# An LSTM and a GRU in lockstep: every product as four column tiles, and the recurrence in plain f32

**Profile.** One profiled execution on the slowest core, in us unless ns is written; L12 is line 12 of the kernel. 1 busy time (PEld: TensorE's weight loads), 2 busy tenths in 40 slices (PEclk: granted clock), 3 DMA queues, 4 the chain that ended last, 5 costly groups with the idle time before them and its releaser, 6 DMA issues.

```text
span 85.7 us, 2842 instructions
## 1 busy us (share of the span) xinstructions
PE 79.8 (93%) x1072; PEld 73.7 (86%) x1074; DVE 54.6 (64%) x315; ACT 44.3 (52%) x209; POOL 10.6 (12%) x30
## 2 busy tenths in 40 slices
PE   5798999999999999999999999999999998999930
PEld 2157989999999999999999999999999998977510
DVE  0432477477777877777787778777777787764330
ACT  1530465467566646664666466646664646462300
POOL 5960301010101010101010101010101010100000
PEclk9999999999999999999999999999999999999998
DMA  0899400000000000000001000100010001000101
GB/s 0 217 268 185 105 0 0 8 0 4 0 11 0 10 21 8 0 25 6 8 0 31 11 0 0 31 8 0 0 31 8 4 0 38 0 0 5 30 0 31
DMA packets 4417, 2.36 MB, mean 28 GB/s; under 512 B 1252, under 2 KB 4100, under 8 KB 4404
## 3 DMA queue, kind: packets, MB, share of 16 engines
q1 hardware_dynamic: 3732, 1.97, 10.0%
q0 software_dynamic: 96, 0.20, 0.8%
q10 hardware_dynamic: 576, 0.02, 0.4%
HBM read 1.66 MB, written 0.52 MB: 25 GB/s over the span
## 4 chain that ended last, share of the span: by engine, by line
PE 83%; DMA 7%; DVE 3%; SPq 1%; ACT 1%; issue 1%
PE lstm_ps L466 29%; PE rh_ps L466 27%; PE z_ps L466 12%; DMA Wh_raw<-in_L_cond_Wh_dram 7%; PE idle_ps L490 6%; PE y_ps L466 3%; PE y_ps L629 2%; PE z_ps L473 2%; PE y_ps L554 1%; SPq L204 1%; ACT hh L323 1%; DVE G L353 1%; DVE Pz L353 1%; SPq L205 0%; DVE RH L353 0%
## 5 line engine op out<-in xcount | busy, mean ns | idle before, releaser
L466 PE MATMUL lstm_ps<-H_part,Wh_part 128*128 128x32 f16 x620 | 20.5, 177 | 0.0
L466 PEld LDWEIGHTS lstm_ps<-H_part,Wh_part 128*128 128x128 bf16 x620 | 19.7, 96 | 0.5 <-issue 0.3
L490 PE MATMUL idle_ps<-busy 128*128 128x320 bf16 (+1 forms) x45 | 15.2, 368 | 0.0
L466 PE MATMUL rh_ps<-X,gW 128*128 128x64 f32 x64 | 13.9, 300 | 0.1
L353 DVE SCALAR_TENSOR_TENSOR vu<-gates 128x64 f32<-128x64 f32 x32 | 7.3, 228 | 9.6 <-ACT gates L307 9.0
L256 POOL TENSOR_TENSOR X<-X,H 128x64 f32<-128x64 f32 x16 | 5.2, 327 | 61.6 <-PE rh_ps L466 35.0
L307 ACT ACTIVATE gates<-lstm_ps 128x128 f32<-128x128 f32 x32 | 8.9, 277 | 7.2 <-PE lstm_ps L466 5.5
L466 PE MATMUL rh_ps<-G,gU 128*128 128x32 f32 x62 | 12.1, 277 | 0.2
L466 PE MATMUL z_ps<-G,gU 128*128 128x32 f32 x62 | 11.6, 269 | 0.0
L323 ACT ACTIVATE hh<-rh_ps 128x32 f32<-128x32 f32 x32 | 6.3, 197 | 10.1 <-PE rh_ps L466 10.1
L466 PE MATMUL lstm_ps<-X,Wx_s 128*128 128x128 f32 x56 | 11.4, 308 | 0.0
(11 more groups left out here) (74 smaller groups left out, 113.8 us busy)
## 6 DMA issues: line engine op xcount, KB each, us to landing
out_dram<-y_rows SPq DMA_DIRECT2D x8, 64.0 KB
x_rows<-in_x_dram SPq DMA_DIRECT2D x4, 112.0 KB, 4.6
Wx_raw<-in_L_cond_Wx_dram SPq DMA_DIRECT2D x1, 256.0 KB, 3.2
Wh_raw<-in_L_cond_Wh_dram SPq DMA_DIRECT2D x1, 256.0 KB, 5.9
x_rows<-in_x_dram SPq DMA_DIRECT2D x1, 64.0 KB
gU_raw<-in_L_cond_U_r_dram POOLq DMA_DIRECT2D x1, 64.0 KB, 3.6
gU_raw<-in_L_cond_U_z_dram POOLq DMA_DIRECT2D x1, 64.0 KB, 4.0
gU_raw<-in_L_cond_U_dram POOLq DMA_DIRECT2D x1, 64.0 KB, 4.7
```

The costliest lines, as they stand in the source:

```text
L466: return nc.tensor.matmul(out_, lhsT, rhs, start=False, stop=False, skip_group_check=True)
L490: return nc.tensor.matmul(bank_[:, 0:cols], busy[:, :].to_broadcast([P, P]), busy[:, :].to_broadcast([P, cols]), start=True, stop=True, sk ...
```

**Old kernel.**

| | before |
|---|---|
| median of 3 runs | 87.07 us (86.85 to 87.84) |
| span of the profiled execution | 85.7 us |
| PE busy | 79.8 us (93%), 1072 instructions |
| PEld (weight loads) busy | 73.7 us (86%), 1074 instructions |
| DVE busy | 54.6 us (64%), 315 instructions |
| ACT busy | 44.3 us (52%), 209 instructions |
| POOL busy | 10.6 us (12%), 30 instructions |
| granted TensorE clock | 0.9 or more of full in every slice but the last |
| steady slots, 22.5 to 60 us | PE busy 37.5 of 37.5 us, granted clock 1.00 |
| chain that ended last | PE 83%, DMA 7%, DVE 3% of the span |

**Computes.**

```python
# LSTM over x, h0 = cond, c0 = 0
a = x[:, t] @ Wx + b + h @ Wh              # 128 -> 4 x 128
i, f, o = sigmoid(a[:, :H]), sigmoid(a[:, H:2*H]), sigmoid(a[:, 2*H:3*H])
g = tanh(a[:, 3*H:])
c = f * c + i * g
h = o * tanh(c)
x = x + hs                                 # first residual
# GRU over the new x, h0 = 0, vz = cond @ C_z + b_z, and so on
z = sigmoid(x[:, t] @ W_z + h @ U_z + vz)
r = sigmoid(x[:, t] @ W_r + h @ U_r + vr)
hh = tanh(x[:, t] @ W + (r * h) @ U + vh)
h = (1 - z) * h + z * hh
x = x + hs                                 # second residual, the output
```

**Modification.** Each product, transpose and matmul of zeros is issued as four, one for each 32 stationary columns, which write to the 32 partitions of the output that answer to them. The LSTM recurrence is one f32 product per gate: the bf16 parts of Wh and the f16 parts of h are gone, with the ScalarE, VectorE and GpSimd operations that made them. The matmul of zeros at the end of slots 2 to 30 is gone.

```diff
+    STRIP = 32
...
-    FILL = 320
...
             dve.wait_ge(wh_in, 16)
             for c, e, scale in SCALED:
-                nc.vector.tensor_scalar(Wh_part[:, 0, c:e], Wh_raw[:, c:e], scale, None, ALU.mult).then_inc(wh_step, 1)
-            for j, (c, e, scale) in enumerate(SCALED):
-                dve.wait_ge(wh_step, j + 1)
-                stt(Wh_left[:, c:e], Wh_raw[:, c:e], scale, Wh_part[:, 0, c:e],
-                    ALU.mult, ALU.subtract).then_inc(wh_left_ready, 1)
+                nc.vector.tensor_scalar(Wh_s[:, c:e], Wh_raw[:, c:e], scale, None, ALU.mult).then_inc(wh_ready, 1)
...
                     dve.wait_ge(th_ready, t + 1)
-                    stt(H_part[:, b_, 0, :], gates[:, b_, 2 * N:3 * N], 1.0, th[:, b_, :],
-                        ALU.add, ALU.mult).then_inc(h_hi_ready, 1)
                     stt(H[:, hc:hc + N], gates[:, b_, 2 * N:3 * N], 1.0, th[:, b_, :],
                         ALU.add, ALU.mult).then_inc(h_ready, 1)
...
-                if t < T - 1:
-
-                    dve.wait_ge(h_ready, t + 1)
-                    nc.vector.tensor_tensor(H_part[:, b_, 1, :], H[:, hc:hc + N], H_part[:, b_, 0, :],
-                                            ALU.subtract).then_inc(h_lo_ready, 1)
...
             def mm(out_, lhsT, rhs):
 
-                return nc.tensor.matmul(out_, lhsT, rhs, start=False, stop=False, skip_group_check=True)
+                for c in range(0, P, STRIP):
+                    last = nc.tensor.matmul(out_[c:c + STRIP], lhsT[:, c:c + STRIP], rhs, start=False, stop=False,
+                                            skip_group_check=True)
+                return last
+
+            def mm_first(out_, lhsT, rhs, stop=True):
+
+                for c in range(0, P, STRIP):
+                    last = nc.tensor.matmul(out_[c:c + STRIP], lhsT[:, c:c + STRIP], rhs, start=True, stop=stop,
+                                            skip_group_check=True)
+                return last
...
-                return nc.tensor.matmul(bank_[:, 0:cols], busy[:, :].to_broadcast([P, P]),
-                                        busy[:, :].to_broadcast([P, cols]),
-                                        start=True, stop=True, skip_group_check=True)
+                return mm_first(bank_[:, 0:cols], busy[:, :].to_broadcast([P, P]), busy[:, :].to_broadcast([P, cols]))
...
-            def recurrent(t, g, part, hpart):
-
-                return mm(gate_cols(t // TG, g)[:, t % TG, :], Wh_part[:, part, g * P:(g + 1) * P],
-                          H_part[:, (t - 1) % 2, hpart, :])
+            def recurrent(t, g):
+
+                hc = (t - 1) % TG * N
+                return mm(gate_cols(t // TG, g)[:, t % TG, :], Wh_s[:, g * P:(g + 1) * P], H[:, hc:hc + N])
...
-                    pe.wait_ge(h_hi_ready, t)
+                    pe.wait_ge(h_ready, t)
                     for gate in range(NG):
-                        for part in range(3):
-                            recurrent(t, gate, part, 0)
-                    pe.wait_ge(h_lo_ready, t)
-                    for gate in range(NG):
-                        for part in range(2):
-                            last = recurrent(t, gate, part, 1)
+                        last = recurrent(t, gate)
                     last.then_inc(lstm_pre, 1)
...
-                if 2 <= t < T - 1:
-                    keep_busy(1, FILL)
                 if t >= T - 1:
                     keep_busy(2)
```

More of the change, by code:

```diff
@@ L6 @@
 BF16 = mybir.dt.bfloat16
-F16 = mybir.dt.float16
 ALU = mybir.AluOpType
@@ L68, in lstm_then_gru_residual @@
         Wx_s = sb("Wx_s", [P, NG * P])
-        Wh_part = sb("Wh_part", [P, 3, NG * P], BF16)
-        Wh_left = sb("Wh_left", [P, NG * P])
+        Wh_s = sb("Wh_s", [P, NG * P])
         gW_raw = sb("gW_raw", [P, 3, P])
@@ L85, in lstm_then_gru_residual @@
         H = sb("H", [P, TG * N])
-        H_part = sb("H_part", [P, 2, 2, N], F16)
         X1 = sb("X1", [P, TG * N])
@@ L133, in lstm_then_gru_residual @@
         wx_ready = sem("wx_ready")
-        wh_step = sem("wh_step")
-        wh_left_ready = sem("wh_left_ready")
         wh_ready = sem("wh_ready")
@@ L144, in lstm_then_gru_residual @@
         c_ready = sem("c_ready")
-        h_hi_ready = sem("h_hi_ready")
         h_ready = sem("h_ready")
-        h_lo_ready = sem("h_lo_ready")
         g_ready = sem("g_ready")
@@ L236, in _ @@
                                         ALU.mult).then_inc(b_ready, 1)
-            pool.wait_ge(wh_step, 4)
-            nc.gpsimd.tensor_tensor(Wh_part[:, 2, 2 * P:], Wh_left[:, 2 * P:], Wh_part[:, 1, 2 * P:],
-                                    ALU.subtract).then_inc(wh_ready, 1)
             def slot(t):
@@ L294, in x2_copy @@
                 nc.scalar.mul(X2[:, a * P:e * P], xT_ps[i][:, 0:(e - a) * P], 2.0).then_inc(x2_ready, 1)
[L297 to L300, removed]
             def slot(t):
@@ L472, in x_transpose @@
                 for q in range(a, e):
-                    last = nc.tensor.transpose(xT_ps[i][:, (q - a) * P:(q - a + 1) * P], x_rows[:, q, :], ident[:, :])
+                    last = mm_first(xT_ps[i][:, (q - a) * P:(q - a + 1) * P], x_rows[:, q, :], ident[:, :])
                 last.then_inc(xT_ready, 1)
@@ L510, in _ @@
             pe.wait_ge(cond_in, 16)
-            nc.tensor.transpose(cond_ps[:, 0:N], cond_rows[:, :], ident[0:N, 0:N]).then_inc(condT_ps_ready, 1)
+            mm_first(cond_ps[:, 0:N], cond_rows[:, :], ident[0:N, 0:N]).then_inc(condT_ps_ready, 1)
             pe.wait_ge(first_seeded, NG)
@@ L536, in slot @@
                     if t == 1:
-                        pe.wait_ge(wh_step, 4)
                         pe.wait_ge(wh_ready, 2)
-                    pe.wait_ge(h_hi_ready, t)
+                    pe.wait_ge(h_ready, t)
                     for gate in range(NG):
-                        for part in range(3):
-                            recurrent(t, gate, part, 0)
-                    pe.wait_ge(h_lo_ready, t)
-                    for gate in range(NG):
-                        for part in range(2):
-                            last = recurrent(t, gate, part, 1)
+                        last = recurrent(t, gate)
                     last.then_inc(lstm_pre, 1)
@@ L553, in slot @@
                     for j in range(3):
-                        last = nc.tensor.matmul(cond_ps[:, V_COLS + j * N:V_COLS + (j + 1) * N], gC[:, j, :], condT[:, :],
-                                                start=(j == 0), stop=True, skip_group_check=True)
+                        last = (mm_first if j == 0 else mm)(cond_ps[:, V_COLS + j * N:V_COLS + (j + 1) * N], gC[:, j, :],
+                                                            condT[:, :])
                     last.then_inc(v_ps_ready, 1)
@@ L628, in y_x1 @@
                     pe.wait_ge(y_rows_ready, q)
-                nc.tensor.matmul(y_ps[:, 0:P], X1[:, :], ident[:, :], start=True, stop=False,
-                                 skip_group_check=True).then_inc(yx_done, 1)
+                mm_first(y_ps[:, 0:P], X1[:, :], ident[:, :], stop=False).then_inc(yx_done, 1)
             def y_g(q):
```

**Effect.** The edit cost 3.5% of the run time.

The changed kernel takes 90.44 us (median of 4 runs, 90.15 to 90.84) where the kernel before takes 87.45 us beside it (4 runs, 86.85 to 87.96). The ratio is 1.0353, with a 95% interval of 1.0278 to 1.0427: slower by 3.5%. Some runs of a kernel lie over 1.5% above its fastest, in a slower state that says nothing of the kernel, and comparisons leave these out.

What follows compares the result with a forecast made beforehand. PE was taken to bound the steady slots, with the LSTM's loop just beside it; 0.15 us times 30 slots is 4.5 us, plus 0.5 us at the start: 87.1 - 5 = 82, predicted 82.0 us, between 77 and 92.

Steps and rivals of the forecast that it cites:

- The step that failed: Steady slots: with tiles overlapping, PE stops being the limit; about 2.07 us falls to about 1.92, 4.5 us over 30 slots.
- The adverse case named: Recurrence: tiles don't overlap, 25 ns per instruction, 0.8 us in place of 0.49, about 94 us; slower by over 1%: 0.24.
- the 25 ns of the forecast: LSTM recurrence before the change: price of each of twenty bf16 products, 0.49 us together.
- 12 to 15: Column tiles: estimated ns for each small instruction, as tiles on different columns overlap in part.
- The forecast's 0.4 to 0.5 us for the recurrence: LSTM recurrence after the change: 32 instructions in place of 20, as before or a little less.
- the forecast 1.92: Steady slot after the change: length in us, set by the loop through ScalarE and VectorE, down from about 2.07.
- the 0.5 us that was put down to it: Start of the kernel: estimated gain from the shorter preparation of Wh.
- the LSTM's loop 0.13 us beside it: Steady slots before: 0.66 us of products, then 1.28 us of ScalarE and VectorE work, 0.13 us left over for filler.
- The clock: Steady slots: losing the full clock, with PE idling between products, would also lead to about 94 us; no separate chance.

**Why the prediction was wrong.**

The forecast was 82.0 us, faster, with a range of 77 to 92; the kernel took 90.44 us, 3.5% slower than before. The time is inside the range, and the direction was not the one forecast.

**The main cause: TensorE runs out of instructions.** The change turns a slot of about 66 TensorE instructions (weight loads and matmuls) into one of about 160: an f32 product is two loads and two matmuls, and four column tiles make 16 of it. In the kernel after, TensorE stops every 256 instructions, for 0.2 to 1.1 us, with nothing to wait for that the profile shows, and each such stretch lasts 3.62 us (36.17 us for ten) with 2.62 us of work in it. 160 instructions then cost 160 / 256 x 3.62 = 2.26 us per slot, above the 2.07 us of before, whatever they do; the ten stretches hold 16 slots, and 36.17 / 16 is 2.26 too. The counts of instruction packets go with it:

| kernel | PE and PEld instructions | packets of 16 KB in q8 | time |
|---|---|---|---|
| before | 2146 | 8 | 86.6 to 87.5 us |
| tiles of 64 | 2728 | 10 | 83.26 and 83.51 us (two more runs 84.98 and 85.25) |
| tiles of 32 in the recurrence alone | 3212 | 12 | 88.38 us |
| after (tiles of 32) | 5456 | 21 | 90.44 us |
| after, with the filler | 5514 | 21 | 90.13 us |
| after, with 16 tiny matmuls more per slot | 6384 | 25 | 102.97 us |

In the upper three the steady slots have no stalls of this kind, and their times go by other limits. In the lower three the packets are the limit. Two runs show it as a cause. Halving the instructions, with two tiles of 64 in place of four of 32, took the stalls away and gave 83.26 and 83.51 us (84.25 us is the median of all four runs), although each recurrence took 0.66 us in place of 0.46. Adding 928 instructions (29 slots of 16 matmuls of 8 columns with their loads), 3.6 packets' worth, cost 12.5 us, where 3.6 x 3.62 is 13; their work on TensorE is about 0.16 us per slot, 4.6 us in all, by an estimate from the 10 ns of a small tile, and TensorE had idle time for it.

The trace shows what the 3.62 us consist of. Each of the ten stretches has one instruction packet; it starts on average 1.25 us after the stall before it ended, its transfer takes 1.05 us, and the next stall ends 1.32 us after it has landed. So the transfer is under a third of the time, and packets follow one another without overlap.

The Trainium skill, in "Runtime: NRT & Kernel Launch", section "Instruction fetch mechanics", says that instructions are brought in by the engine's own DMA queue in 16 KiB blocks of 256, and that crossing a block boundary is "mostly hidden". The trace agrees with the blocks, to one instruction in 256. On the second it agrees in the kernel before, where one packet comes in about 8 us and no steady slot stalls, and disagrees in the kernel after, where one comes in 3.62 us and TensorE stands still for 0.2 to 1.1 us at each.

**The step that failed** was the claim that, once the tiles overlap, TensorE stops being the limit and the slot falls to the loop through ScalarE and VectorE, 1.92 us. The instructions had been counted, 32 in place of 20 and eight in place of two, but each was priced by its time on TensorE alone; the weight loads, as many again, were not counted, and how fast instructions reach the engine was not asked. That term was zero in the sum; it is up to 1.1 us every 256 instructions, and brings the slot from 1.84 us without a stall to 2.26 us on average.

**The adverse case named was the wrong one.** It said that each small instruction would keep the 25 ns of the kernel before, 0.8 us for the recurrence and 94 us in all. The recurrence took 0.46 us from the first start to the last end. The sign of the outcome was in it, the mechanism was not: recurrences that don't stall are shorter than before.

**What held.** Tiles on different columns overlap, more than estimated: the 25 ns of the forecast was the distance between the starts of small matmuls, and by that measure the tiles are at 8 ns (32 starts in 0.26 us), where it had 12 to 15, a figure that no row of the kernel before supported. The forecast's 0.4 to 0.5 us for the recurrence is close to the 0.46 us from first start to last end only because that adds the length of the last matmul, about 0.2 us; measured in this way the recurrence of before took 0.66 us. In a slot without a stall (the starts of two recurrences at 19.81 and 21.65) the length was 1.84 us against the forecast 1.92, and VectorE and ScalarE took nearly their old time between the products (1.32 us from the last product's end to h, 1.28 before). Had all of the slots been like that, 30 x 0.23 us would have come off the time. The start gave the 0.5 us that was put down to it, or a little less: the second recurrence begins at 14.29 us, where it began at 14.76.

**A loop was overlooked.** The forecast had TensorE as the limit of before, with the LSTM's loop 0.13 us beside it. The GRU has a loop too, from its state G through the reset gate, the candidate product and back to G, and in a steady slot of before it took 2.07 us, the whole slot, with RH and G ready only 0.06 us before TensorE loaded weights for them. With four tiles in the LSTM recurrence alone and full-width products elsewhere the kernel had no stalls and took 88.38 us (87.71 to 89.00), slower than before by 1.7% (0.3 to 3.2%): the GRU's loop still took 2.06 us, and the shorter recurrence gained nothing. With tiles in the GRU's products too, as the change has them, the same loop takes 1.85 us where nothing stalls (18.63 to 20.48 us).

**The clock mattered little.** In the profiled run it fell to half for part of the last third (0.90 of full on average from 60 to 77 us). Among the four runs of the changed kernel, two at a mean granted clock of 0.99 took 90.15 and 90.20 us and two at 0.96 took 90.69 and 90.84 us: about 0.6 us of the 3.0 us lost, and at 0.99 it is still slower than before. With one full-width matmul of zeros put back at the end of each slot, the profiled run kept the full clock from 60 to 77 us, and the kernel took 90.13 us. In the kernel with tiny matmuls, a stretch of 256 instructions at half clock took 3.57 us and one at full clock 3.63. TensorE computes for 2.6 us of every 3.6 us, so a slower clock mostly eats idle time.

**What stays open.** That the packets' delivery is the limit is shown by counts and doses; why the next packet does not start earlier, and what passes in the 1.25 us before a transfer and the 1.32 us after it, no run here shows. Whether changing between tiled and full-width products costs anything was not measured by itself. And how fast the fully tiled kernel would be with its instructions at hand was not run; the 1.84 us slot is the only sign of it.

**What to carry to other kernels.**

Count the instructions per microsecond of each engine, loads with the matmuls, before splitting work finer: here one block of 256 per 3.6 us was the ceiling for TensorE, 70 instructions per us, and a kernel that asked for 160 per slot of 2 us met it. In a profile the signature is idle time put down to "issue" on a busy engine, at changing places of the program, with a constant number of instructions between. Where tiles pay, take the widest that still gives the overlap that is needed: two of 64 beat four of 32 by 6 us or more here. Look for every loop that carries a state from step to step: shortening the work on one gains nothing while another is as long as the slot.

**What the runs showed of the hardware that was not expected.**

- Where TensorE ran dry, 256 of its instructions took at least 3.26 us: 3.62 us on average over ten stretches of the kernel after, and 3.56 over eight of the kernel with tiny matmuls added, at full clock and at half. The transfer of the packet was 1.05 us of the 3.62.
- A full f32 product of 32 columns costs 0.22 us of TensorE as one of 128 stationary columns. Four of them took 0.66 us from first start to last end as two tiles of 64 each, and 0.46 us as four tiles of 32.
- The Trainium skill, in "TensorE: Matmul & The Clock Gate", section "Back-to-back issue gap", has about 25 ns as the least distance between small matmuls. For bf16 products on the whole array the trace agrees (20 in 0.49 us); the 32 matmuls on four column tiles start 8 ns apart on average (0.26 us from first to last start), closer together than that.
